# Spreading the first attention vectors by TensorE, and storing the second ends' sums from SyncE, in a four-layer graph network kernel

## What was changed

The attention vectors of the first three heads are no longer broadcast by six DMAs of 384 KB. They are loaded as rows (each of the two arrays of eight rows twice, to 32 partitions), ScalarE and VectorE split them into a high part on 32 partitions and a low part on 32 more, and TensorE multiplies them with a matrix that selects one row and repeats it 128 times; ScalarE copies each of the six results into G, where the dot products find it as before. The twelve matmuls stand between those of heads 0 to 2, in pairs of banks that are free there. The counting of edges waits for each one-hot matrix by itself, not for all 16. In layer 1 SyncE, not GpSimd, stores the second ends' sums to DRAM, and three of the four DMA-gathered tiles come earlier in the order of the edges. The semaphores exped3, exped2, lowest3, lowest2, weights3 and weights2 are merged with exped, lowest and weights of the earlier layers; the diff of these lines is left out.

```diff
@@ -269,7 +269,7 @@
         BY_PE = ET - len(BY_DMA)
-        EDGES = [0, 1, 2, 3, 4, 5, 6, 7, 8, 12, 9, 13, 10, 14, 15, 11]
+        EDGES = [0, 1, 2, 3, 4, 5, 12, 6, 7, 13, 8, 9, 14, 10, 15, 11]
         ends_dram = [nc.dram_tensor(name, (P, D), F32, kind="Internal").ap() for name in ("first_ends", "second_ends")]
@@ -277,6 +277,16 @@
         xm_hi, xm_lo = (parts[:, TSLOTS * CHUNK + j * D:TSLOTS * CHUNK + (j + 1) * D] for j in range(2))
+        HEADS = 3
+        vec_rows = tmp[0:32, 0, :]
+        vec_parts = parts[0:64, 4 * CHUNK + 3 * D:4 * CHUNK + 4 * D]
+        vec_sel = parts[0:64, 4 * CHUNK + 2 * D:4 * CHUNK + 2 * D + 16]
+        def vec_pair(i):
+            return (SB, TP, TP, AC, AC, AC)[i]
@@ -329,7 +339,7 @@
-            return g // 3 + 1
+            return g // 3
@@ -451,6 +461,9 @@
                 if n == L1D["agg_W1", 0]:
+                    sp.wait_ge(ev("q_sum"), 2)
+                    sp.dma_start(ends_dram[1], tmp[:, 2, :]).then_inc(ev("ends1"), 16)
@@ -482,16 +495,15 @@
                 chunk(n)
-                if n == 1:
-                    load_arow(0)
+                if n == 0:
+                    for k in range(2):
+                        for j, name in enumerate(("L0_gnn_a_src1", "L0_gnn_a_dst1")):
+                            sp.dma_start(vec_rows[16 * k + 8 * j:16 * k + 8 * j + 8, :], io[name]).then_inc(ev("ld_vecs"), 16)
                 if n == 2:
                     sp.dma_start(bst[64 + KT:64 + 2 * KT, :], rows_of("L1_gnn_agg_b2")).then_inc(ev("ld_bst"), 16)
-                for g in (1, 2):
-                    if n == 3 * g + 2:
-                        load_arow(g)
                 if n == 20:
@@ -714,8 +726,8 @@
             def count_edges():
-                pe.wait_ge(ev("onehots"), ET)
                 for t in range(ET):
+                    pe.wait_ge(ev("onehots"), t + 1)
                     last = pe.matmul(AC[:, 0, 0:REL * P], ohd[:, t, :], ohk[:, t, :], start=t == 0, stop=t == ET - 1)
@@ -751,19 +763,44 @@
+            def spread_vector(i):
+                g, j = i // 2, i % 2
+                if i == 0:
+                    pe.wait_ge(ev("vecs_lo"), 2)
+                elif i == 3:
+                    pe.wait_ge(ev("cnt_out"), 1)
+                elif i > 1:
+                    pe.wait_ge(ev("vecs_out"), i)
+                for h in range(2):
+                    last = pe.matmul(vec_pair(i)[:, h, 0:HALF], vec_sel[:, 8 * j + g:8 * j + g + 1].broadcast_to((64, P)),
+                                     half(vec_parts, h), start=True, stop=True)
+                last.then_inc(ev("vecs"), 1)
             w1(0, 0, L0W1[0, 0], 0)
+            spread_vector(0)
+            spread_vector(1)
             w1(0, 1, L0W1[0, 1], 0)
             pe.wait_ge(ev("ld_bst"), 16 * 4)
+            pe.wait_ge(ev("vecs_out"), 1)
             pe.transpose(SB[:, 1, 0:NB], bst, ident[0:NB, 0:NB]).then_inc(ev("bst"), 1)
             w1(1, 0, L0W1[1, 0], 0)
+            spread_vector(2)
+            spread_vector(3)
             w1(1, 1, L0W1[1, 1], 0, lambda: turn(0))
+            pe.wait_ge(ev("vecs_out"), 3)
             aggregate_T(0)
+            spread_vector(4)
             w1(2, 0, L0W1[2, 0], 0)
+            spread_vector(5)
             spread(1)
             turn(1)
+            pe.wait_ge(ev("vecs_out"), 2 * HEADS)
             w2(0, 0, L0W2[0, 0], True, False)
@@ -1314,16 +1351,29 @@
             act.activation(xhi, xT[:, :], ACT.Copy).then_inc(ev("x_hi"), 1)
+            act.wait_ge(ev("ld_vecs"), 64)
+            act.activation(vec_parts[0:32, :], vec_rows, ACT.Copy).then_inc(ev("vecs_hi"), 1)
+            def vector_out(i):
+                act.wait_ge(ev("vecs"), i + 1)
+                act.activation(cols(arow(i // 2)[i % 2]), two(vec_pair(i)), ACT.Copy).then_inc(ev("vecs_out"), 1)
+            vector_out(0)
+            vector_out(1)
             h_out(0, L0W1[0, 1])
             expo(0)
+            vector_out(2)
+            vector_out(3)
             hi_chunk(L0W1[2, 0])
             h_out(1, L0W1[1, 1])
+            vector_out(4)
             act.wait_ge(ev("biasT"), 1)
             elu_exp(0)
+            vector_out(5)
             expo(1)
@@ -1649,7 +1699,10 @@
             def dots(g):
-                dve.wait_ge(ev(f"arow{g % 3}"), 32 * loads_of(g))
+                if g < HEADS:
+                    dve.wait_ge(ev("vecs_out"), 2 * g + 2)
+                else:
+                    dve.wait_ge(ev(f"arow{g % 3}"), 32 * loads_of(g))
                 c = width(g)
@@ -1818,6 +1871,7 @@
             step(dve.tensor_copy(iota16[:, :], iota[:, :]))
+            dve.tensor_tensor(vec_sel, ident[0:64, 0:16], ident[0:64, 32:48], ALU.add).then_inc(ev("vecs_lo"), 1)
             xt_half(0)
@@ -1825,6 +1879,10 @@
                 dve.tensor_scalar(ohk[:, t, :], iota16[:, :], idf[:, 1, t:t + 1], None, ALU.is_equal).then_inc(ev("onehots"), 1)
+                if t == 4:
+                    dve.wait_ge(ev("vecs_hi"), 1)
+                    dve.tensor_tensor(vec_parts[32:64, :], vec_rows, vec_parts[0:32, :].bitcast(F32), ALU.subtract)\
+                       .then_inc(ev("vecs_lo"), 1)
             def lo_chunk(n):
@@ -2228,9 +2286,7 @@
                 rows(i, 0)
-            pool.wait_ge(ev("q_sum"), 2)
-            pool.dma_start(ends_dram[1], tmp[:, 2, :]).then_inc(ev("ends"), 16)
-            pool.wait_ge(ev("ends"), 32)
+            pool.wait_ge(ev("ends1"), 16)
             for i in range(len(BY_DMA)):
```

More of the change, by code:

```diff
@@ L1066, in turn3 @@
             def turn3(v):
-                pe.wait_ge(ev("weights3"), v + 1)
+                pe.wait_ge(ev("weights"), NG + v + 1)
                 if v >= 2:
@@ L1140, in turn2 @@
             def turn2():
-                pe.wait_ge(ev("weights2"), 1)
+                pe.wait_ge(ev("weights"), NG + H3 + 1)
                 for r in range(REL):
@@ L1549, in exp3 @@
             def exp3(v):
-                act.wait_ge(ev("lowest3"), v + 1)
-                act.activation(weight3(v), score3(v), ACT.Exp, bias=low3[:, v:v + 1], scale=-1.0).then_inc(ev("exped3"), 1)
+                act.wait_ge(ev("lowest"), NG + v + 1)
+                act.activation(weight3(v), score3(v), ACT.Exp, bias=low3[:, v:v + 1], scale=-1.0).then_inc(ev("exped"), 1)
             def turned3_out(v):
@@ L1617, in _ @@
                 act.activation(half(G[:, 1, :], h), SB[:, h, 0:HALF], ACT.Copy).then_inc(ev("xr_out"), 1)
-            act.wait_ge(ev("lowest2"), 1)
-            act.activation(weight3(H3), score3(H3), ACT.Exp, bias=run3[:, 3:4], scale=-1.0).then_inc(ev("exped2"), 1)
+            act.wait_ge(ev("lowest"), NG + H3 + 1)
+            act.activation(weight3(H3), score3(H3), ACT.Exp, bias=run3[:, 3:4], scale=-1.0).then_inc(ev("exped"), 1)
             act.wait_ge(ev("xr_half"), 1)
@@ L1803, in lowest3 @@
                 done(dve.tensor_tensor_reduce(s, s, far3[:, :, :].rearrange("p r n -> p (r n)"), 1.0, 3e38, ALU.add, ALU.min,
-                                              low3[:, v:v + 1]), "lowest3")
+                                              low3[:, v:v + 1]), "lowest")
             def weights3(v):
-                dve.wait_ge(ev("exped3"), v + 1)
+                dve.wait_ge(ev("exped"), NG + v + 1)
                 w, total = weight3(v), inv3[:, v:v + 1]
                 done(dve.tensor_tensor_reduce(w, w, cnt3[:, :, :].rearrange("p r n -> p (r n)"), 1.0, 0.0, ALU.mult, ALU.add,
-                                              total), "weights3")
+                                              total), "weights")
             def inverses(v0, v1):
@@ L2184, in _ @@
             scores2(1, AC[:, 1, :], 3)
-            done(dve.tensor_reduce(lowest, run3[:, 0:REL], mybir.AxisListType.X, ALU.min), "lowest2")
-            dve.wait_ge(ev("exped2"), 1)
+            done(dve.tensor_reduce(lowest, run3[:, 0:REL], mybir.AxisListType.X, ALU.min), "lowest")
+            dve.wait_ge(ev("exped"), NG + H3 + 1)
             done(dve.tensor_tensor_reduce(weight3(H3), weight3(H3), cnt3[:, :, :].rearrange("p r n -> p (r n)"), 1.0, 0.0,
-                                          ALU.mult, ALU.add, total), "weights2")
+                                          ALU.mult, ALU.add, total), "weights")
             step(dve.tensor_scalar(total, total, TINY, None, ALU.add))
```

## The program it belongs to

```python
# layer 0, eight heads of 768 features, then one (edges: the 2048 and a self-loop per node)
h = (x @ W1).reshape(n, 8, 768)
alpha_src = einsum('nhc,hc->nh', h, a_src)      # a_src, a_dst: [8, 768]
alpha_dst = einsum('nhc,hc->nh', h, a_dst)
e = leaky_relu(alpha_src[src] + alpha_dst[dst], 0.2)
p = exp(e - segment_max(e, dst)[dst])
out = segment_sum(h[src] * (p / segment_sum(p, dst)[dst])[:, :, None], dst) + b
# layer 1, a message per edge
h = per-type linear of x, by node type
m = relu(concat([h[row], h[col]], 1) @ msg_W1 + msg_b1) @ msg_W2 + msg_b2
agg = segment_sum(m * sigmoid(edge_net(edge_attr)), col)
h = h + mlp(agg); h = layernorm(h @ out_W + out_b + x)
# layers 2 and 3: a four-head attention layer and a relational one
```

## The kernel as it stood

| | us |
|---|---|
| median of 3 runs | 424.75 |
| lowest, highest | 424.6, 428.46 |
| the profiled execution's own time | 425.75 |
| its span | 423.8 |
| PE (TensorE matmul) busy | 404.3 (95%) |
| DVE (VectorE) busy | 304.5 (72%) |
| ACT (ScalarE) busy | 200.9 (47%) |
| POOL (GpSimd) busy | 19.1 (5%) |
| DMA | 117.61 MB, mean 277 GB/s |

### One profiled run, no edit

One profiled execution on the slowest core, in us unless ns is written; L12 is line 12 of the kernel. 1 busy time (PEld: TensorE's weight loads), 2 busy tenths in 40 slices (PEclk: granted clock), 3 DMA queues, 4 the chain that ended last, 5 costly groups with the idle time before them and its releaser, 6 DMA issues.

```text
span 423.8 us, 6012 instructions
## 1 busy us (share of the span) xinstructions
PE 404.3 (95%) x2194; PEld 333.5 (79%) x2194; DVE 304.5 (72%) x609; ACT 200.9 (47%) x308; POOL 19.1 (5%) x29
## 2 busy tenths in 40 slices
PE   6998998999999999999999899999999999999994
PEld 3575868889888865987799699995456989999962
DVE  5863877898899678976575946952688867767763
ACT  2154366677576423554468644101124647645511
POOL 4000000000000000000144000010000000000000
PEclk9999999999999999999999999999999999999998
DMA  8999999999999606999255999089999957700001
GB/s 296 363 400 402 399 401 402 387 401 397 402 402 366 230 12 238 375 403 402 83 186 152 372 400 346 15 310 392 345 347 338 365 206 257 264 2 2 0 2 37
DMA packets 43509, 117.61 MB, mean 277 GB/s; under 512 B 4580, under 2 KB 5201, under 8 KB 43224
## 3 DMA queue, kind: packets, MB, share of 16 engines
q1 hardware_dynamic: 42248, 113.27, 71.1%
q0 software_dynamic: 800, 3.93, 2.9%
q10 hardware_dynamic: 432, 0.02, 0.1%
HBM read 116.04 MB, written 1.18 MB: 277 GB/s over the span
## 4 chain that ended last, share of the span: by engine, by line
PE 56%; issue 20%; DMA 10%; DVE 7%; ACT 3%; SPq 3%; POOL 1%; POOLq 0%; DVEq 0%; ACTq 0%
PE AC L553 7%; PE HP L553 6%; PE AC L537 6%; PE HP L537 6%; PE AC L842 5%; DMA G<-L_gnn_a_dst_dram 4%; DMA raw<-L_gnn_W_dram 4%; DMA Hs<-L_gnn_agg_b_dram 2%; PE HP L962 2%; PE SB L980 2%; PE TP L962 2%; PE AC L932 2%; PE TP L648 2%; PE AC L831 2%; PE AC L833 1%
## 5 line engine op out<-in xcount | busy, mean ns | idle before, releaser
L1644 DVE TENSOR_TENSOR parts<-raw,parts 128x1152 fp32r<-128x1152 f32 (+1 forms) x70 | 89.6, 1310 | 20.6 <-ACT parts L1209 19.9
L1209 ACT ACTIVATE parts<-raw 128x1152 fp32r<-128x1152 f32 (+1 forms) x70 | 76.6, 1123 | 21.7 <-DMA raw<-L_gnn_W_dram 12.0
L553 PE MATMUL HP<-parts 128*128 128x384 f32 x306 | 58.4, 344 | 1.0 <-DVE parts L1644 0.7
L553 PEld LDWEIGHTS HP<-parts 128*128 128x128 f32 x306 | 52.7, 188 | 3.7 <-DVE parts L1644 1.5
L553 PE MATMUL AC<-parts 128*128 128x384 f32 x228 | 43.1, 341 | 0.9 <-DVE parts L1712 0.6
L537 PE MATMUL AC<-raw,elT 128*128 128x384 f32 x128 | 43.3, 486 | 0.0
L553 PEld LDWEIGHTS AC<-parts 128*128 128x128 f32 x228 | 39.2, 188 | 2.3 <-DVE parts L1712 0.8
L537 PEld LDWEIGHTS AC<-raw,elT 128*128 128x128 f32 x128 | 23.4, 190 | 14.2 <-issue 0.5
L537 PE MATMUL HP<-raw,xT 128*128 128x512 f32 (+1 forms) x84 | 33.7, 548 | 0.3 <-ACT xT L1198 0.3
L1672 DVE CUSTOM_DVE_ANT_0 tmp<-Hs,G 128x768 f32<-128x768 f32 (+1 forms) x24 | 20.8, 868 | 15.6 <-ACT Hs L1247 7.7
L537 PEld LDWEIGHTS HP<-raw,xT 128*128 128x128 f32 x84 | 15.3, 190 | 13.5 <-issue 9.1
(11 more groups left out here) (288 smaller groups left out, 681.1 us busy)
## 6 DMA issues: line engine op xcount, KB each, us to landing
raw<-L_gnn_W_dram SPq DMA_DIRECT2D x42, 1152.0 KB, 15.0
raw<-L_gnn_W_type_dram SPq DMA_DIRECT2D x12, 1152.0 KB, 10.5
raw<-L_gnn_W_dram SPq DMA_DIRECT2D x16, 768.0 KB, 8.3
raw<-L_gnn_msg_W_dram SPq DMA_DIRECT2D x6, 1152.0 KB, 16.0
raw<-L_gnn_agg_W_dram SPq DMA_DIRECT2D x4, 1152.0 KB, 10.5
G<-L_gnn_a_src_dram SPq DMA_DIRECT2D x10, 384.0 KB, 12.5
G<-L_gnn_a_dst_dram SPq DMA_DIRECT2D x10, 384.0 KB, 13.1
raw<-L_gnn_W_dram SPq DMA_DIRECT2D x6, 384.0 KB, 6.0
```

Of the source, the lines that this page charges most:

```text
L553: return pe.matmul(o, x[:, kt * P:(kt + 1) * P], w[:, j, :], start=start and first, stop=stop and final)
L1209: act.activation(hi_of(k), half_of(k), ACT.Copy).then_inc(ev("hi_made"), 1)
L1644: dve.tensor_tensor(lo_of(k), half_of(k), hi_of(k).bitcast(F32), ALU.subtract).then_inc(ev("lo_made"), 1)
```

## On the chip

Run time went down by 0.58%.

| | before | after |
|---|---|---|
| median, us | 426.28 (20 runs) | 424.0 (20 runs) |
| lowest, highest | 424.17, 428.75 | 422.98, 424.63 |
| profiled execution, its time and span | 425.75, 423.8 | 424.19, 422.4 |

The ratio is 0.9942, 95% interval 0.9927 to 0.9957: 2.3 us faster in the medians. The two profiled executions differ by only 1.4 us of span, and the highest time fell by 4.1 us where the lowest fell by 1.2.

What follows compares the result with a forecast made beforehand. The prediction took TensorE to bound the kernel, still waiting in two places. It summed 424.75 - 3.2 + 2.2 + 0.2 - 1.3 = 422.6 us and predicted 422.5 us, 80% range 420.3 to 424.9.

Steps and rivals of the forecast that it cites:

- the two places: The start, where TensorE waits on the load queue, about -0.9 us net, and the edge stage, 1.3 us of 2.6 idle.
- Both early waits go: Start, 20 to 80 us: TensorE's idle stretches of 1.7 and 1.4 us should go, with 0.2 perhaps elsewhere: about 3.2 us.
- The twelve matmuls cost 2.2 us: Start: twelve added one-pass matmuls of 384 columns, 0.19 us each, at most 2.2 us, all on TensorE's path.
- ScalarE's copies: Start: six copies of 0.81 us on ScalarE delay the early exponentials, which have some slack: 0.2 us.
- The net of the start: Start: waits removed, less the added matmuls and ScalarE's copies, nets about -0.9 us.
- The new tile order: Edge stage: the four tiles that arrive by DMA stand further apart, taking 1.3 us of TensorE's 2.6 us idle.
- The store from SyncE: Edge stage: SyncE stores at once, second gathers come 4 to 5 us earlier; alone it gives nothing more.
- the strongest way to slower: Copies ahead of ScalarE's weight halves and exponentials, late second-end gathers: 3 us new waits beside 2.2 us of matmuls, 426.5 us.

## Afterwards

### Why the prediction was right, and where its terms were off

The forecast was 422.5 us from 424.75, a ratio of 0.995; 0.9942 was measured (424.0 us against 426.28). The direction and the size hold, but the size in part by luck: in the traces the two places together gave 1.5 us at most, against a forecast of 2.1, and a cause that the prediction did not have made up for it.

**The main cause.** The gain comes with the 2.36 MB of broadcast loads that the change takes out of the queue: with them put back alone the median was 426.55 us, a ratio of 1.0004 to the kernel before. In the first profile they stood behind two waits of TensorE, 1.7 us near 41 us and 1.4 us near 73 us. In the traces their removal only about pays for the twelve new matmuls: the transpose of x for layer 1 starts at 150.69 us after the change, and before it at 151.68, 150.20 and 150.65 us in three executions. What they took from the median shows in TensorE's clock, which slowed part of the executions and no longer does. Of 52 executions of the kernel before, 25 had a mean granted clock under 0.995, with a median of 426.7 us; the other 27 had 425.2. That is 0.7 us under the median of the 52 and 1.1 us under the 426.28 of the comparison. After the change none of 20 was under 0.995, and none of 20 of two other kernels that keep TensorE free of the early waits (one with the old order of tiles, one with the same bytes loaded for nobody). With the broadcasts put back alone, five of ten were again, with a median of 427.4 us, and the other five took 424.4, close to the 424.0 after the change. The edge stage gives another 0.5 us of the gain.

What happens in a slowed execution is shown by one trace, of the kernel with the broadcasts put back. Behind a wait of 1.85 us near 73 us the granted clock of a 4 us stretch was 0.57, for the most part the lower of its two levels, 1.2 and 2.4 GHz, and twelve matmuls took 5.73 us in place of 4.04. In another execution with a wait of 1.37 us at the same place it stayed at 1.00, but so it did in one of the kernel before with a wait of 1.79 us: the length of the wait alone doesn't decide it. The Trainium skill, "TensorE: Matmul & The Clock Gate", section "HAM oscillation — how this bites in real kernels", describes the same course in a kernel that waits for DMA: the clock is throttled in the wait, and the next matmuls start slow. The trace with the 0.57 agrees; the one with the wait of 1.79 us shows no such fall.

**Both early waits go, worth 3.2 us: right.** TensorE idles in neither stretch after the change. From the second aggregation to the transpose of x, where both waits lie, the kernel after takes 108.70 us, and the kernel before 113.08, 112.35 and 111.45 us in its three traces: 2.8 to 4.4 us saved, since some waits under 0.3 us went too.

**The twelve matmuls cost 2.2 us, with 0.2 us for ScalarE's copies: too low.** The prediction took 0.19 us each from a run of full 128-row matmuls. Eight of them lengthened TensorE's path by 2.60 us alone (23.29 us against 20.69 between two landmarks without a wait), 0.65 us a pair and so 0.33 each; all twelve come to 3.9 us by estimate. The copies cost nothing that shows. The net of the start, forecast as a gain of 0.9 us, was between a gain of 1.0 and a loss of 0.5 us against the three traces of the kernel before.

**The new tile order takes 1.3 of the 2.6 us of idle time in the edge stage: wrong.** The stage became 0.54 us shorter. Spacing the tiles did remove most of the waits around them, 2.3 us of them down to 0.2, but the first DMA tile now waits for its rows: VectorE 2.15 us and TensorE 1.30. With the old order alone put back the stage took 36.26 us against 35.99, and the kernel 424.76 us.

**The store from SyncE brings the gathers 4 to 5 us forward: wrong, and with it the 1.3 us.** The prediction counted GpSimd's whole wait of 4.91 us as saved. But the store takes 4.7 us to land from SyncE as well; what is saved is only GpSimd's place in its own queue, and the first gather started 2.6 us earlier in the stage (217.82 against 221.44, less the 1.0 us by which all is earlier). That is too little for a tile that is needed three places, some 6 us, sooner. The prediction also said that the store alone gives nothing but makes the new order possible. With the old order put back and SyncE's store kept the stage was 0.27 us shorter than before in one trace, so next to nothing; and the second half was right: with the store back on GpSimd the kernel took 428.76 us, slower than before by 0.58%, as TensorE then waited 3.28 us and its clock fell behind it (0.59 and 0.56 in the next two 2 us stretches). The prediction named such late gathers as part of the strongest way to slower, 426.5 us; it would have come so, and worse, without the store.

**What the sum lacked.** It left out what a wait does to the matmuls behind it, and it took its waits from one execution. The traced pair of executions differs by 1.4 us, of which 1.0 in the start and 0.5 in the edge stage, and in neither was the clock low before 380 us; the medians differ by 2.3. The lowest times differ by 1.2, the highest by 4.1.

**What stays open.** No execution with a mean clock under 0.995 was caught in a trace of the start; the one traced fall had 0.995. Those of the kernel before with 0.988 (427.5 us and more) may have more than one fall. That TensorE's wait, and not the late loads beside it, makes the longer executions rests on counts: five of ten low clocks with the broadcasts that it waits for, none of ten with the same bytes that it doesn't wait for. Filling the two waits with idle matmuls in the kernel before should have shown it directly and did not: the median moved by 0.08% with an interval of 0.2% to either side, and two of ten clocks stayed low against four of thirteen. And of the 1.2 us between 425.2 and 424.0, the medians without low clocks, only the edge stage's 0.5 is found in traces.

### What to carry to other kernels

Where TensorE is 95% busy, a short wait is still worth finding: price it with the matmuls behind it at the lower clock, and compare many executions, since one profile can show a run in which the clock held or the wait was long (near 40 us it was 1.67, 0.50 and 0 us in three). Loads that repeat a row over all partitions cost the queue every byte they write; where the queue is the bound and TensorE has gaps, selecting matmuls can replace them, here at 0.65 us of TensorE's path for 768 columns. Price such a pair between other work, not from a long run of matmuls. Before a consumer is moved earlier, price the whole chain to its data: here the store's landing time did not shrink by issuing it from another engine.

### What the runs showed of the hardware

- The granted clock fell to 0.57 over 4 us behind a wait of 1.85 us, and to 0.59 and 0.56 over 2 us each behind one of 3.28 us; behind waits of 1.79 and 1.37 us (start) and 1.30 us (edge stage) it stayed at 1.00 in the traced executions.
- A store of 384 KB to DRAM took 4.7 us from issue to landing from SyncE (4.9 with the old order of tiles), and 5.2 and 4.7 us from GpSimd. The Trainium skill, "DMA: Bandwidth & Descriptors", section "Issuing engine by pattern", calls the path from SyncE generally faster; for this store the traces show no difference that would matter.
- Two one-pass matmuls of 384 columns with 64 rows started 0.44 us ahead of what followed, and four such pairs between other work lengthened TensorE's path by 0.65 us each; eighteen matmuls of 384 columns with 128 rows took 3.40 us, or 0.38 a pair.
